# Blocks 4 to 7 of the key/value projection loaded already turned; blocks 0 to 3 normalised in two halves on two engines

### What does this kernel compute?

```python
x = L0_attn_q                      # (2, 4096, 4096) f32
x = x + _layernorm(attn(_layernorm(x), w_qkv, w_dense))     # 32 heads, 8 KV heads, causal
x = x + _layernorm(ffn(_layernorm(x), w12, b12, w3, b3))    # silu(x1) * x2, then w3
# inside attn, the part that the change touches:
qkv = q @ w_qkv.T                  # q is the normalised x; keys and values have 1024 columns each
qs, ks, vs = jnp.split(qkv, np.cumsum(SPLITS)[:-1], axis=-1)
```

### What does the change do?

`FIRST` goes from 8 to 4. Blocks 4 to 7 are no longer loaded as they lie and transposed: they are loaded turned, and their means and variances come from `spread` matmuls. For blocks 4 to 6 these stand at new places, `MEAN_EARLY` and `VAR_EARLY`, given as (group, tile, matmul); in group 0 tiles 8 to 15 are the key tiles. The ScalarE and VectorE programs get the steps for these blocks, the load of block 5 stands at key tile 1 of group 0 in place of key tile 4, and that of block 6 at key tile 5 in place of 7. The PSUM banks of the key and value tiles rotate over three from tile 8 on (over four up to tile 15 before), since the fourth holds mean and variance. For blocks 0 to 3 VectorE now scales the first 2048 columns and ScalarE the other 2048, with a bias `nmr` of minus mean times rstd, which VectorE computes. ScalarE also takes one logarithm of a constant ahead of the first block.

```diff
--- before.py
+++ after.py
@@ -30,11 +30,13 @@
 KB = 1024
 LEAD = 2
 
-FIRST = 8
+FIRST = 4
 
 
 MEAN_AT = {(3, 0): 3, (6, 16): 4, (9, 28): 5, (12, 16): 6}
 VAR_AT = {(4, 28): 3, (8, 8): 4, (11, 28): 5, (14, 16): 6}
+MEAN_EARLY = {(0, 9, 16): 4, (0, 13, 8): 5, (1, 0, 16): 6}
+VAR_EARLY = {(0, 11, 8): 4, (0, 15, 0): 5, (1, 2, 8): 6}
 
 
 
@@ -301,11 +303,11 @@
 
 
 def kv_bank(e):
-    return e % 4 if e < 16 else e % 3
+    return e % 4 if e < 8 else (e + 1) % 3
 
 
 def kv_free(e):
-    return e - 3 if e < 16 else e - 2
+    return e - 3 if e < 11 else e - 2
 
 
 def build():
@@ -359,9 +361,9 @@
     sxa = sb("sxa", [128, 128], F32, 205 * KB)
     rstd_at = [sb("rsa", [128, 128], F32, 205 * KB + 512), sb("rsb", [128, 128], F32, MI + 1376)]
     frac = bsb[:, FRAC_COL:FRAC_COL + 1].to_broadcast([128, 128])
-    xnf = [sb("xn0", [128, 2, D], BF16, 128 * KB), sb("xn1", [128, 2, D], BF16, 144 * KB),
-           sb("xn2", [128, 2, D], BF16, 64 * KB), sb("xn3", [128, 2, D], BF16, 80 * KB)]
-    xn = [a[:, :, 0:2048] for a in xnf]
+    xnf = [sb("xn0", [128, 4, 2048], BF16, 128 * KB), sb("xn1", [128, 4, 2048], BF16, 144 * KB),
+           sb("xn2", [128, 4, 2048], BF16, 64 * KB), sb("xn3", [128, 4, 2048], BF16, 80 * KB)]
+    xn = [a[:, :, 0:1024] for a in xnf]
     xnt = sb("xnt", [128, 5, IC, 128], BF16, 160 * KB)
     kvst = sb("kvst", [128, 4, 512], BF16, 200 * KB)
     vst0 = sb("vst0", [128, 8, 512], BF16, 144 * KB)
...
@@ -532,49 +534,44 @@
         def turn_x(b, q):
             if q == 0:
                 t.wait_ge(s_nm, b + 1)
-            turn(4 * b + q, xn[xin_of(b)][:, q // 2, 1024 * (q % 2):1024 * (q % 2 + 1)])
+            if q == 2:
+                t.wait_ge(s_m1, b + 1)
+            turn(4 * b + q, xn[xin_of(b)][:, q, :])
 
         def spread(g, tile, i):
-            b = 4 * g + MEAN_AT.get((tile, i), -NBLK)
+            b = MEAN_EARLY.get((g, tile, i), 4 * g + MEAN_AT.get((tile, i), -NBLK) if g else -1)
             if FIRST <= b < NK:
                 t.wait_ge(s_sx, b - FIRST + 1)
-                if b > FIRST:
+                if b == FIRST:
+                    t.wait_ge(s_ev, 8)
+                else:
                     t.wait_ge(s_rb, b - FIRST)
                 t.matmul(mean_at, frac, sxa, start=True, stop=True, skip_group_check=True).then_inc(s_mn, 1)
-            b = 4 * g + VAR_AT.get((tile, i), -NBLK)
+            b = VAR_EARLY.get((g, tile, i), 4 * g + VAR_AT.get((tile, i), -NBLK) if g else -1)
             if FIRST <= b < NK:
                 t.wait_ge(s_sqs, b - FIRST + 1)
                 t.matmul(var_at, frac, sqs[:, 0, :], start=True, stop=True, skip_group_check=True).then_inc(s_vr, 1)
 
-        def value_part(b, h, turning):
+        def value_part(b, h):
             e = ev_v(b, h)
-            if b < FIRST:
-                t.wait_ge(s_te, 4 * (b + 1))
-            else:
-                t.wait_ge(s_nh, 2 * (b - FIRST) + 1)
-            if e >= 4:
-                t.wait_ge(s_ev, kv_free(e))
+            t.wait_ge(s_nh, 2 * (b - FIRST) + 1)
+            t.wait_ge(s_ev, kv_free(e))
             for i in range(IC):
-                if b >= FIRST and h == 0 and i == 16:
+                if h == 0 and i == 16:
                     t.wait_ge(s_nh, 2 * (b - FIRST) + 2)
-                if turning is not None and i % 8 == 0:
-                    turn_x(turning, i // 8)
                 spread(b // 4, e % 16, i)
                 mm = t.matmul(pp[:, kv_bank(e), :], xnt[:, R.xslot(b), i, :], wv[:, h, i, :],
                               start=(i == 0), stop=(i == IC - 1))
             mm.then_inc(s_acc, 1)
 
-        def key_part(g, h, turning):
+        def key_part(g, h):
             e = ev_k(g, h)
             s0 = R.slot0(g)
             t.wait_ge(s_ev, kv_free(e))
             if g == 0:
                 t.wait_ge(s_wk[h], 16)
             for i in range(IC):
-                if turning is not None and i % 8 == 0:
-                    turn_x(turning, i // 8)
-                if g >= 1:
-                    spread(g, e % 16, i)
+                spread(g, e % 16, i)
                 mm = t.matmul(pp[:, kv_bank(e), :], wk[:, h, i, :], xnt[:, s0:s0 + 4, i, :],
                               start=(i == 0), stop=(i == IC - 1))
             mm.then_inc(s_acc, 1)
@@ -621,10 +618,10 @@
             else:
                 for k in range(4):
                     b = 4 * g + k
-                    value_part(b, 0, b + 1 if k < 3 and b + 1 < FIRST else None)
-                    value_part(b, 1, None)
+                    value_part(b, 0)
+                    value_part(b, 1)
             for h in range(KVH):
-                key_part(g, h, 4 if g == 0 and h == 4 else None)
+                key_part(g, h)
 
         def query_matmul(x):
             k, i = x // IC, x % IC
...
@@ -939,7 +936,7 @@
             s.wait_ge(s_mv, k + 1)
             s.activation(ltm[:, par:par + 1], mvt[:, par, 1:2], AF.Ln,
                          bias=bsb[:, EPS_COL:EPS_COL + 1]).then_inc(s_lg, 1)
-            s.wait_ge(s_lg, k + 1)
+            s.wait_ge(s_lg, k + 2)
             s.activation(rst[:, par:par + 1], ltm[:, par:par + 1], AF.Exp, scale=-0.5).then_inc(s_rs, 1)
 
         def copy_turned(b):
@@ -983,8 +980,12 @@
             s.activation(rstd_at[b % 2], var_at, AF.Exp, scale=-0.5).then_inc(s_rb, 1)
 
         s.wait_ge(s_const, 32)
+        s.activation(ltm[:, 3:4], bsb[:, EPS_COL:EPS_COL + 1], AF.Ln).then_inc(s_lg, 1)
         for k in range(4):
             rstd(k)
+            s.wait_ge(s_nmr, k + 1)
+            s.activation(xn[k][:, 2:4, :], xin[k][:, 2048:4096].rearrange("p (q c) -> p q c", q=2), AF.Identity,
+                         bias=nmr[:, k % 2:k % 2 + 1], scale=rst[:, k:k + 1]).then_inc(s_m1, 1)
             copy_turned(k)
         for g in range(NG):
             if g == 0:
@@ -992,14 +993,13 @@
                     evict_kv(ev_v(k, 0))
                 for k in range(4):
                     evict_kv(ev_v(k, 1))
-                rstd(4)
             else:
                 for k in range(4):
                     b = 4 * g + k
-                    if k < 3 and b + 1 < FIRST:
-                        copy_turned(b + 1)
-                        if b + 2 < FIRST:
-                            rstd(b + 2)
+                    if b == 4:
+                        squares(6)
+                    if b == 5:
+                        rstd_spread(6)
                     evict_kv(ev_v(b, 0))
                     if k == 1:
                         squares(4 * g + 3)
@@ -1009,9 +1009,14 @@
                     if k == 2:
                         squares(4 * g + 4)
             for h in range(KVH):
-                if g == 0 and h == 4:
-                    copy_turned(4)
-                    rstd(5)
+                if g == 0 and h == 1:
+                    squares(4)
+                if g == 0 and h == 3:
+                    rstd_spread(4)
+                if g == 0 and h == 5:
+                    squares(5)
+                if g == 0 and h == 7:
+                    rstd_spread(5)
                 if g >= 1 and h == 0:
                     rstd_spread(4 * g + 4)
                 evict_kv(ev_k(g, h))
...
@@ -1223,7 +1228,8 @@
                 return
             g, k = b // 4, b % 4
             v.wait_ge(s_rb, b - FIRST + 1)
-            v.wait_ge(s_acc, 16 * (g if k else g - 1))
+            if b > 4:
+                v.wait_ge(s_acc, 16 * (g if k else g - 1))
             stored = R.stored_before(b)
             if stored:
                 v.wait_ge(s_own[R.xslot(b)], 16 * stored)
@@ -1236,15 +1242,31 @@
             par = xin_of(b)
             for c in range(8):
                 if c % 4 == 0:
-                    v.wait_ge(s_x[par][c // 4], 16 if b < 4 else 16 * (b // 2))
+                    v.wait_ge(s_x[par][c // 4], 16)
                 st = v.bn_stats(stx[:, 6 * c:6 * c + 6], xin[par][:, 512 * c:512 * (c + 1)])
             st.then_inc(s_bst, 1)
             aggr(b, stx)
-            normalise(b, xn[par], xin[par].rearrange("p (h c) -> p h c", h=2), s_nm)
+            v.wait_ge(s_rs, b + 1)
+            if b >= 2:
+                v.wait_ge(s_m1, b - 1)
+            v.tensor_scalar(nmr[:, b % 2:b % 2 + 1], mvt[:, b, 0:1], rst[:, b:b + 1], -1.0,
+                            ALU.mult, ALU.mult).then_inc(s_nmr, 1)
+            normalise(b, xn[b][:, 0:2, :], xin[b][:, 0:2048].rearrange("p (q c) -> p q c", q=2), s_nm)
+        sums(4)
+        centre(4)
+        normed(4)
+        sums(5)
+        centre(5)
+        sums(6)
         for g in range(1, NK // 4):
             normed(4 * g + 1)
-            normed(4 * g + 2)
-            sums(4 * g + 3)
+            if g == 1:
+                centre(6)
+                sums(7)
+                normed(6)
+            else:
+                normed(4 * g + 2)
+                sums(4 * g + 3)
             centre(4 * g + 3)
             normed(4 * g + 3)
             sums(4 * g + 4)
...
@@ -1726,12 +1748,7 @@
         def load_x(b):
             if b >= NK:
```

(20 more changed lines are left out.)

### Where does the old version spend its time?

How to read it: one execution, slowest core, us unless ns; L and a number is a source line. 1 busy time by engine, 2 the same in 40 slices (tenths; PEclk the granted TensorE clock), 3 DMA queues, 4 the chain that set the end, 5 groups by cost and what they waited for, 6 DMA issues and landing times.

```text
span 3445.3 us, 47338 instructions; the slowest of 8 cores (3379.2 to 3445.3 us)
## 1 busy us (share of the span) xinstructions
PE 3347.9 (97%) x16928; PEld 1641.0 (48%) x16928; DVE 1864.3 (54%) x1735; ACT 1151.2 (33%) x1347; POOL 357.7 (10%) x508
## 2 busy tenths in 40 slices
PE   6999999999999999999999899999999999999997
PEld 3444444444444444444444344475555555544454
DVE  3256667666148888888889410175444444412126
ACT  2122222222157788788778300132000000000004
POOL 1000000000001112112112301010000001100000
PEclk9999999999999999999999999999999999999998
DMA  9832222323532232232220735576666656785447
GB/s 217 187 129 92 93 91 106 104 81 128 165 65 47 52 62 50 47 58 57 48 53 10 134 73 103 98 138 136 113 112 112 110 109 109 134 206 104 78 91 236
DMA packets 148694, 356.73 MB, mean 104 GB/s; under 512 B 49760, under 2 KB 87520, under 8 KB 132576
## 3 DMA queue, kind: packets, MB, share of 16 engines
q0 software_dynamic: 48384, 191.91, 31.6%
q1 hardware_dynamic: 100064, 161.61, 14.5%
HBM read 491.88 MB, written 53.48 MB: 158 GB/s over the span
## 4 chain that ended last, share of the span: by engine, by line
PE 91%; DVE 3%; DMA 3%; ACT 1%; issue 1%; POOL 1%; SPq 0%; DVEq 0%; ACTq 0%; POOLq 0%
PE pp L824 18%; PE pp L578 13%; PE pp L563 11%; PE pp L727 11%; PE pp L644 11%; PE pp L877 9%; PE pp L671 3%; PE pp L690 3%; PE pp L673 3%; PE pp L692 3%; PE pp L590 2%; DVE acc L1322 2%; PE pp L815 1%; DMA yout<-oqr 1%; DMA xres<-xb 1%
## 5 line engine op out<-in xcount | busy, mean ns | idle before, releaser
L1060 ACT ACTIVATE pex<-pp,bsb 128x1024 bf16<-128x1024 f32 (+1 forms) x632 | 679.9, 1085 | 157.2 <-PE pp L673 134.2
L1322 DVE TENSOR_TENSOR acc<-acc,pex 128x1024 f32<-128x1024 f32 x488 | 616.6, 1263 | 80.1 <-ACT pex L1060 44.0
L644 PE MATMUL pp<-xto,wq 128*128 128x384 bf16 (+1 forms) x2048 | 487.7, 352 | 9.2 <-ACT q L1035 8.4
L578 PE MATMUL pp<-xnt,wk 128*128 128x512 bf16 x2048 | 448.9, 379 | 0.0
L877 PE MATMUL pp<-ring,x4g 128*128 128x512 bf16 (+1 forms) x2016 | 389.6, 357 | 5.9 <-DMA x4g<-X4DR 5.9
L727 PE MATMUL pp<-ring,attn 128*128 128x512 bf16 (+1 forms) x2016 | 392.8, 356 | 1.0 <-ACT ytm L1079 1.0
L563 PE MATMUL pp<-wv,xnt 128*128 128x512 bf16 x1792 | 392.6, 379 | 0.0
L578 PEld LDWEIGHTS pp<-xnt,wk 128*128 128x128 bf16 x2048 | 200.3, 98 | 234.0
L644 PEld LDWEIGHTS pp<-xto,wq 128*128 128x128 bf16 x2048 | 197.2, 98 | 239.7 <-issue 30.7
L877 PEld LDWEIGHTS pp<-ring,x4g 128*128 128x128 bf16 x2016 | 197.7, 98 | 197.9 <-issue 8.7
L727 PEld LDWEIGHTS pp<-ring,attn 128*128 128x128 bf16 x2016 | 196.8, 98 | 187.8 <-issue 3.8
(11 more groups left out here) (113 smaller groups left out, 2991.4 us busy)
## 6 DMA issues: line engine op xcount, KB each, us to landing
raw<-wgd POOLq DMA_DIRECT2D x120, 512.0 KB, 7.1
xt<-xbt SPq DMA_DIRECT2D x48, 1024.0 KB, 7.5
wq<-wqd POOLq DMA_DIRECT2D x32, 1024.0 KB, 7.9
ring<-wdd POOLq DMA_DIRECT2D x64, 512.0 KB, 5.6
ring<-w3d POOLq DMA_DIRECT2D x64, 512.0 KB, 7.3
xs<-xb SPq DMA_DIRECT2D x16, 1024.0 KB, 11.8
wv<-wvd POOLq DMA_DIRECT2D x16, 512.0 KB, 31.5
wk<-wkd POOLq DMA_DIRECT2D x8, 1024.0 KB, 58.1
```

Of the source, the lines that this page charges most:

```text
L578: mm = t.matmul(pp[:, kv_bank(e), :], wk[:, h, i, :], xnt[:, s0:s0 + 4, i, :], start=(i == 0), stop=(i == IC - 1))
L644: mm = t.matmul(pp[:, bank, 0:128 * w], wq[:, h, i, :], xto[:, lo:lo + w, 128 * i:128 * (i + 1)], start=(i == 0), stop=(i == IC - 1))
L1060: s.activation(M.pex[:, n % R.npex, 0:w], src[:, 0:w], AF.Exp, bias=bsb[:, SHIFT_COL:SHIFT_COL + 1]).then_inc(s_exp, 1)
L1322: v.tensor_tensor(both, both, ex.rearrange("p (a c) -> p a c", a=2), ALU.add).then_inc(s_add, 1)
```

### How long did it take before?

| | |
|---|---|
| median of 3 runs | 3444.18 us (3442.39 to 3677.15) |
| the profiled execution's own time | 3446.81 us |
| its span, slowest core (core 7) | 3445.3 us |
| spans of the eight cores | 3379.2 to 3445.3 us (core 3: 3441.9) |
| PE busy | 3347.9 us, 97% of the span |
| DVE busy | 1864.3 us, 54% |
| ACT busy | 1151.2 us, 33% |
| chain that ended last | PE 91%, DVE 3%, DMA 3% |
| PE lines of the key/value part in that chain | L578 13%, L563 11%, L590 2% |

### What happened to the run time?

New time over old: 1.0056, so slower.

The changed kernel takes 3462.4 us (median) against 3445.5 us: ratio 1.0056, 95% interval 1.0044 to 1.0068, some 17 to 19 us slower. The medians are of all runs of a kernel, and the ratios leave out the runs in which the cores of one die had a lower granted clock throughout. The profiled execution took 3461.0 us; its slowest core, again core 7, has a span of 3458.5 us (3445.3 before), core 3 one of 3454.9 us (3441.9 before).

The account below looks back on a forecast made before the run. TensorE was taken as the limit from about 60 us on. Wait 14.7, less 8.2 saved, plus 1 of clock gave about 7 us more: 3444.2 + 7 = 3451 us, range 3438 to 3462.

Parts of the forecast that it names:

- The wait at block 4's mean: Middle of the second key part: TensorE comes at 117.0 us, sums ready at 131.7 us, so it stands 14.7 us.
- No second wait at block 5's mean: Group 0's keys, block 5: later means have the spacing of groups already working this way, so no stall was summed.
- the way to a slower time: Second stall at block 5's mean: load waits for value stores, lands near 153 us, mean due near 158; no separate chance.
- Clock behind the waits: After the stall at block 4's mean: the granted clock's return to 1.00 costs 1 to 2 us.
- TensorE's saving: Blocks 4 to 7: 128 transposes removed, 9.8 us, eight mean and variance matmuls added, 1.6 us; 8.2 us less.
- Variances without waits: Means and variances after block 4's mean: spaced as in groups that already work this way, so no wait added.
- Halved normalising gives 1 us or less: Blocks 0 to 3, before 60 us: loads and ScalarE's copies hold TensorE, so halving gives 1 us or less.
- What the change would be worth without its waits: Faster case: block 4 lands some 15 us sooner, the stall vanishes, 8 us gain remains, 3436 us; no separate chance.

Follow-up runs that it names:

- the thin loads: Changed kernel with 15/16 of the loads of blocks 4 and 5 left out, GpSimd filling the rest with zeros: 3451.0 us, ratio 1.0028.

### Why was the prediction right and wrong?

The prediction was 3451 us, 7 us more, from 3438 to 3462 us; 3462.4 us were measured, 17 us more. The direction was right, and so was the first wait; a second wait was put at nothing, the clock behind the waits, the variances' waits and TensorE's saving were mis-sized, and the forecast came out at less than half of the measured difference, 0.4 us outside its range.

**Main cause of the measured outcome.** The changed kernel puts the means of blocks 4 and 5 as matmuls between the key matmuls of group 0, the first of them 48 matmuls in, where the kernel before first asked for block 4 after 128. TensorE, which had waited 0.2 us there before, stands until the blocks' sums are there: 16.5 us in two waits on core 7, and 5.3 us more go by the lower clock behind them. The blocks are late by the order in their DMA queue. Block 4's load stands behind four value stores whose packets carry about 1 KB, and that queue and the key weights' queue moved nearly the same number of packets (497 against 495, but 0.53 against 3.03 MB, between 80 and 100 us). With block 4's load alone put ahead of the stores it was whole at 98.7 us in place of 120.9, so the order in the queue is what held it; that the two queues take turns by packet is read from the counts. Block 5's load waits until all eight value stores have landed, at 145 us. With both loads ahead of the stores, at the same volume (with the buffer from which the values are stored moved, and the last key weights behind the stores, so that block 5's buffer is free in time), both waits were gone, and the kernel took 3449.0 us, ratio 1.0008 (0.9998 to 1.0019), in place of 1.0056. The Trainium skill, page "DMA: Bandwidth & Descriptors", section "Queues, rings and completion order", says that each DMA engine "round-robins between the queue rows it has work for, at *packet* granularity". The two queues' nearly equal packet counts agree.

**The wait at block 4's mean (forecast 14.7 us): right, 11.0 us on core 7 and 12.3 to 14.3 us on the other seven.** The instant at which TensorE comes to it, 10.5 us into the keys, was right. The landing was taken from the kernel before on core 7, 128.15 us, and was 120.9 there, within the scatter over the cores, 119.0 to 133.4 us before and 120.8 to 129.8 us after. The reason, queues shared with the key weights, was half right: the load's own volume was not what held it. With 15/16 of its bytes left out it landed at 114 us.

**No second wait at block 5's mean: the step that failed first.** The prediction saw this load's gate, and put it at 153 us landed with the mean due at 158; so it was named as the way to a slower time and not put into the sum. The mean came due sooner, at 154.3 us, as on core 7 the keys had started 3.3 us sooner and the first wait was 3.7 us shorter, less 2.9 us of clock; the load was whole later, at 155.9 us, and its sums ready near 159.5: 5.5 us. The two waits are not two prices. When block 4's mean alone was put 48 matmuls later, or block 4's load alone ahead of the stores, the first wait went to 0.5 us or less and the second grew to 16.9 and 19.7 us, at the same time of the kernel (ratios 1.0059 and 1.0048). Block 5's sums, ready at 156 to 160 us in these two runs and in the changed kernel, set the end of group 0, and the sum should have started from that instant.

**Clock behind the waits (forecast 1 to 2 us): 5.3 us.** The prediction counted one wait and judged by a stretch with a mean granted clock of 0.83 to 0.88. Behind the waits it was 0.60 for 7.2 us and 0.66 for 7.2 us, which is 2.9 and 2.5 us of work not done; ahead of the first it was 1.00.

**TensorE's saving (forecast 8.2 us): 5.4 us.** The 9.8 us of the transposes were busy time, which counts a transpose's overlap with the next matmul. From start to start one costs 56 ns, 7.2 us for 128; the eight added mean and variance matmuls took 1.8 us of it. The Trainium skill, page "TensorE: Matmul & The Clock Gate", section "Wait — 56ns, not 53.3ns?", gives N / 2.4 GHz + 2.5 ns from start to start for N columns at full clock, 55.6 ns for 128 and 215.7 ns for 512. The trace's 56 and 216 ns agree.

**Variances without waits: 2.2 us.** The spacing of mean and variance was copied from the later groups. In group 1 the variances of blocks 6 and 7 waited 0.4 and 1.8 us, as VectorE was still at other work when their means were done: it began on block 7 3.4 us after its mean, where in a later group at the same spacing of 60 matmuls it began 0.5 us after.

**How the sum came out.** Forecast: 14.7 us of wait, 1 us of clock, 8.2 us saved, 7 us in all. On core 7 between the first key matmul and group 2 it was 16.5 us of waits at the means, 2.2 at the variances, 5.3 of clock and 5.4 saved, 18.6 us (19.2 measured), less 3.3 us by which the keys started sooner. The clock (4 us) and the saving (3 us) were missed by more than the waits at the means (2 us) and the variances (2 us).

**Halved normalising gives 1 us or less: right.** With it undone the kernel took 3461.3 us, ratio 1.0047 (1.0029 to 1.0065), and the key tiles started at 102.1 and 104.9 us on cores 7 and 3 against 103.3 and 103.4 with it.

**What the change would be worth without its waits** was taken as 8 us in the prediction. The nearest run is that with both loads ahead of the stores: level with the kernel before. There 2.2 us of variance waits, 2.2 to 4.8 us for the last key weights and the clock behind them use up the 5.4 us. Not tried were a version free of these too, and one with both means moved later among the matmuls.

Open: the profiled execution ended 13 us later while group 2 had started 16 us later. Over the profiles of cores 3 and 7 the stretch from the start of group 2 to the end took 3158 to 3170 us (3161 and 3164 before), so a few us at group 2 need not reach the end. And with the key weights held back the granted clock fell to 0.82 to 0.84 on some cores for 180 us. Neither was traced to a cause.

### What carries over to other kernels?

A transpose on TensorE that is replaced by a matmul with someone else's sums turns cheap work into a rendezvous: before counting what it saves, list the instant at which each input lands and each instant at which TensorE will ask for it, and start from the latest gate: a wait ahead of it costs little more than the low clock behind that wait. A load's landing is set by what stands ahead of it in its own queue, and by how large the packets are: small stores ahead of a large load, beside another queue with large packets, hold it for tens of microseconds, so urgent loads go ahead of stores that nothing urgent waits for. Price matmuls from start to start and not by busy time, and give every wait the low clock behind it as well.

### What did the runs show of the hardware?

- Two DMA queues with work moved nearly the same number of packets on core 7: 497 and 495 with 0.53 and 3.03 MB, and, with large packets in both, 332 and 361 with 2.46 and 2.16 MB, each in 20 us. Six of the eight cores agree within 18% in the first case; on the other two it was 417 against 542 and 397 against 581.
- The 2 MB of a block were whole 44 us after issue behind small stores and beside the weight loads (77.1 to 120.9 us), 22 us beside the weight loads alone (76.4 to 98.7 us), and 11 us when the weights were nearly through (145.3 to 155.9 us). A 64 KB load behind small stores took 32 to 38 us.
- After waits of 11.0 and 5.5 us in the midst of dense matmuls the mean granted clock was 0.60 and 0.66 over the next 7.2 us, and 1.00 from there.
- With the fifth to eighth load of the key weights held back, four of eight cores had a granted clock of 0.82 from 120 to 300 us (707 matmuls on one of them against 790 to 809 on the others, with waits of their own), and 1.00 after it. It came in pairs of cores, 2 and 3, 4 and 5, 6 and 7, in at least four of six runs; a like dip came once in the changed kernel (cores 0 and 1, 3470.9 us) and once with the thin loads (cores 2 and 3, 3478.4 us).
